# A wait ahead of every group of four scatter transfers in a mixture-of-experts block

### What does this kernel compute?

```python
x = L0_attn_x
x = x + 0.5 * ffn(layernorm(x), router_w, e_bias, gate_w, up_w, down_w, sh_gate_w, sh_up_w, sh_down_w)
x = x + attn(layernorm(x), ...)
x = x + 0.5 * ffn(layernorm(x), ...)

# ffn: 16 experts, each token goes to 4 of them; 2 shared halves for every token
tidx, tw = route(x, router_w, e_bias)               # 4 experts and 4 weights for a token
g = einsum('th,eih->tei', x, gate_w); u = einsum('th,eih->tei', x, up_w)
yo = einsum('tei,ehi->teh', silu(g) * u, down_w)
combine = zeros((T, E)).at[arange(T)[:, None], tidx].add(tw)
return einsum('te,teh->th', combine, yo) + shared_mlp(x)
```

### Which lines change?

In the loop over the blocks of a group, GpSimd waits ahead of every block but the first until all transfers of this group that were issued so far have landed. `nth` is 0 in the first expert block of the layer and 1 in the second, whose semaphores keep on counting; each transfer adds 16.

```diff
@@ -370,6 +370,8 @@
             if XG_OF[g] != g:
                 pool.wait_ge(xT_in_psum, at_event["routed", (XG_OF[g], RP[XG_OF[g]] - 1)] + 1)
             for b in range(GB[g]):
+                if b:
+                    pool.wait_ge(scattered[g], 16 * 4 * (GB[g] * nth + b))
                 scatter(g, b)
                 if g == 0 and b in (1, 2):
                     rstd_of(5 + b)
```

### Where does the old version spend its time?

One profiled execution on the slowest core, in us unless ns is written; L12 is line 12 of the kernel. 1 busy time (PEld: TensorE's weight loads), 2 busy tenths in 40 slices (PEclk: granted clock), 3 DMA queues, 4 the chain that ended last, 5 costly groups with the idle time before them and its releaser, 6 DMA issues. The chain is left out here.

```text
span 1631.1 us, 24033 instructions
## 1 busy us (share of the span) xinstructions
PE 1403.0 (86%) x7430; PEld 1202.1 (74%) x7430; DVE 909.7 (56%) x2136; ACT 713.6 (44%) x1168; POOL 933.7 (57%) x980
## 2 busy tenths in 40 slices
PE   6879999999915689999898999898597899999994
PEld 5768888888814577777676777776576788888883
DVE  5656323546446576777776666654476442255544
ACT  4323444444304455555555554543343344444430
POOL 2677237747455476676757575732147731774746
PEclk9989999999967689999999999999589899999997
DMA  9936557877342000010000000000712665787743
GB/s 374 387 132 228 190 201 256 276 241 260 113 158 94 1 1 27 13 40 14 27 14 28 14 27 1 27 19 9 290 54 104 217 221 176 262 258 251 259 147 123
DMA packets 90245, 225.46 MB, mean 138 GB/s; under 512 B 16640, under 2 KB 28928, under 8 KB 89216
## 3 DMA queue, kind: packets, MB, share of 16 engines
q1 hardware_dynamic: 65536, 156.64, 27.1%
q0 software_dynamic: 24576, 67.14, 12.4%
HBM read 114.67 MB, written 109.05 MB: 137 GB/s over the span
## 5 line engine op out<-in xcount | busy, mean ns | idle before, releaser
L362 POOL DMA_INDIRECT xg<-f_xn,f_rows x256 | 251.4, 982 | 225.3 <-PE f_xT_ps L762 105.2
L386 POOL DMA_INDIRECT f_gbuf<-yg,f_rows x256 | 265.1, 1036 | 145.4 <-issue 73.5
L794 PE MATMUL f_gu_ps<-f_wgu,f_xT 128*128 x1408 | 333.1, 379 | 0.0
L794 PEld LDWEIGHTS f_gu_ps<-f_wgu,f_xT 128*128 128x128 f32 x1408 | 253.8, 190 | 27.2
L825 PE MATMUL f_y_ps<-f_wd,f_hT 128*128 (+1 forms) x960 | 242.1, 380 | 10.5 <-DVE f_hT L621 10.5
L825 PEld LDWEIGHTS f_y_ps<-f_wd,f_hT 128*128 128x128 f32 x960 | 181.2, 190 | 39.8 <-issue 15.6
L613 DVE TENSOR_TENSOR f_h<-f_gu_ps,f_sg 128x256 f32<-128x256 f32 x176 | 74.4, 423 | 222.7 <-ACT f_sg L426 222.0
L413 ACT COPY f_xT<-f_xT_ps 128x512 f32<-128x512 f32 x232 | 135.8, 585 | 114.5 <-PE f_xT_ps L762 102.9
L639 DVE SCALAR_TENSOR_TENSOR f_xin<-f_gbuf,f_w,f_xin 128x256 f32<-128x256 f32 x256 | 124.2, 485 | 76.2 <-DMA f_gbuf<-yg,f_rows 69.3
L426 ACT ACTIVATE f_sg<-f_gu_ps 128x256 f32<-128x256 f32 x176 | 67.5, 383 | 201.2 <-PE f_gu_ps L794 199.0
L1476 DVE SCALAR_TENSOR_TENSOR at_xs<-at_raw,at_taps,at_xs 128x512 f32<-128x512 f32 x132 | 132.5, 1006 | 27.6 <-POOL at_xs L1195 23.7
(11 more groups left out here) (233 smaller groups left out, 2702.9 us busy)
## 6 DMA issues: line engine op xcount, KB each, us to landing
f_xq<-xg SPq DMA_DIRECT2D x88, 512.0 KB, 4.6
yg<-f_yo SPq DMA_DIRECT2D x176, 256.0 KB, 2.6
xg<-f_gbuf SPq DMA_DIRECT2D x32, 512.0 KB, 14.9
f_wgu<-in_gate_up SPq DMA_DIRECT2D x4, 1280.0 KB, 21.5
f_xin<-in_x SPq DMA_DIRECT2D x8, 512.0 KB, 7.1
xg<-f_xn,f_rows POOLq DMA_INDIRECT x256
f_gbuf<-yg,f_rows POOLq DMA_INDIRECT x256, 3.9
x<-f_xin SPq DMA_DIRECT2D x8, 512.0 KB, 4.4
```

The lines of the kernel that those rows point to most:

```text
L362: G.indirect_dma_start(xg[g], bass.IndirectOffsetOnAxis(ap=rows[g][:, b, k:k + 1], axis=0), xn[:, SUB * TILE0[g] + b, :], None, bounds_che ...
L386: G.indirect_dma_start(gbuf[:, n % GBUF, k, :], None, yg[g], bass.IndirectOffsetOnAxis(ap=rows[g][:, b, k:k + 1], axis=0), bounds_check=2 ...
L794: last = T.matmul(gu_ps[:, j % 2, s * 2 * P:(s + 1) * 2 * P], x_of(k, s, d), weight(wgu[:, :, d, :], experts[s]), start=(d == 0), stop=(d ...
```

### What were the times without the change?

| what | value |
|---|---|
| time, median of 3 (lowest to highest) | 1628.81 us (1627.84 to 1631.61) |
| the profiled execution's own time | 1632.83 us |
| its span in the trace | 1631.1 us |
| TensorE busy | 1403.0 us, 86% of the span |
| GpSimd busy | 933.7 us, 57% |
| VectorE busy | 909.7 us, 56% |
| scatter transfers (line 362) | 256 of them, 251.4 us busy, 982 ns mean |
| gather transfers (line 386) | 256 of them, 265.1 us busy, 1036 ns mean |
| chain that ended last, largest lines | gathers 5%, scatters 4%, gate/up matmuls 3% |

### What did the forecast say?

The prediction took GpSimd's sequence of indirect transfers as the chain bounding both expert blocks. Group 0's 27 us and group 2's 16 us made 43 us in the second block, 49 us in the first: 1629 + 92 = 1721 us, range 1700 to 1745.

### What happened to the run time?

Run time went up by 5.8%.

With the wait the kernel takes 1723.97 us (median of 8 runs, 1721.25 to 1727.41); the kernel before took 1629.66 us beside it (8 runs, 1625.52 to 1631.61). The ratio is 1.0584, 95% interval 1.0570 to 1.0598: 94.3 us slower. The profiled execution took 1724.4 us, with a span of 1722.6 us. That of before had taken 1632.83 us, 3.2 us more than its median, so differences between the two traces come out some 3 us short.

A forecast was written before the change was run, and what follows sets the result against it.

The forecast's parts named there:

- Where the waits count: Each expert block: group 0's 11 waits and group 2's 7 reach the path; group 1's 11 (29 us) cost nothing.
- What one wait costs: GpSimd's new wait per block of transfers: one exposed landing of 2.42 us plus some 0.2 us to wake, 2.6 us.
- The 2 us that the prediction took off there: Group 0: two small GpSimd powers for later tokens now run during a flight, lowering 29 us to 27 us.
- The first block's extra: Group 0 of the first expert block: landings longer among weight loads and fills, 6 us added to 43 us, giving 49 us.
- The slack: Group 2, ahead of the first gathers: some 2 us off the 18 us of seven waits, leaving 16 us.
- The way to the other side: GpSimd's issues: if open transfers hold them, a drained queue shortens them, cancelling the wait, about 1626 us; faster by over 0.2%: 2%.

### Why was the prediction right in the sum, and wrong in its terms?

The main cause of the 94.3 us is that GpSimd, which issues the scatters and gathers of an expert block in one sequence, lets the landing of every block pass with nothing else issued, in the two of its three groups of blocks (0, 1 and 2, of 12, 12 and 8 blocks) for which TensorE waits. With the waits in group 0 alone the kernel lost 51.5 us, in group 2 alone 46.0 us, in group 1 alone 1.2 us (ratio 1.0005, 0.9995 to 1.0015). With 52 of such waits but one block of four transfers always in flight it lost 1.3 us: the wait as such costs next to nothing.

**Where the waits count: right.** The prediction put group 0 and group 2 on the path and group 1 off it. TensorE's pause ahead of the first rows that come back from group 0 rose from 15.2 to 33.7 us in the second expert block; group 2's waits made the first gather late, VectorE stood 19.69 us at it and TensorE 17.59 us behind VectorE; group 1's waits, about 70 us in both blocks, were taken from pauses of 52 us each in which GpSimd waits for TensorE anyway.

**What one wait costs: wrong, in both directions.** The prediction used one price, 2.6 us, from a landing of 2.42 us that it counted from the end of the issue, plus 0.2 us for GpSimd to wake, which no row showed. But the trace counts a transfer from the start of its issue. The trace of before already had that: the last issue but one of group 0 starts at 1260.94 us and takes 0.97 us, the last starts 0.30 us later, at 1262.21 us, and that is where the 2.42 us begin. In the changed kernel the transfer at 1323.79 us shows 2.44 us, its issue ends at 1324.76 us, and GpSimd starts the next one at 1326.99 us. So 0.97 us of the landing lie under the issue, 1.47 us are left, 0.76 us go by until the next issue starts, and 0.30 us of the 2.23 us stood there before: 1.93 us a wait. Group 0 of the second block was to cost 27 us and cost 19.3 us. The 2 us that the prediction took off there, for two small GpSimd operations that now run during a landing, were right: ahead of the two issues behind them GpSimd stood 1.28 and 1.18 us instead of 2.2 to 2.4 us.

In group 2 the error runs the other way. In the second block its seven waits were to cost 16 us and cost 23.0 us, 3.2 us each without the usual 0.30 us, because landings there took 2.4 to 4.7 us. SyncE loads quads of 512 KB and stores 256 KB of results in the same stretch; in the second block's group 0, with no such traffic, they took 2.4 to 2.6 us. That the traffic makes them longer is read from where the long ones stand, not from a run that took the traffic away. The trace speaks for it within the group as well: the one landing of 2.44 us (issue at 1467.52 us) found the 16 DMA engines idle from 1468.2 to 1469.0 us, while they were at least half busy from 1451.3 us up to the landing, at 1454.1 us, of one of 3.79 us.

The Trainium skill, "DMA: Bandwidth & Descriptors", section "Anatomy of one DMA", puts about 2.0 us of fixed time and bytes / 436e3 on a transfer issued by GpSimd; for 128 x 1 KB that makes 2.3 us, an estimate, and the quiet landings of 2.43 to 2.56 us come out 0.1 to 0.3 us above it. It calls the fixed part about constant; six of the seven landings in group 2 took 3.3 to 4.7 us, and no run here shows whether the fixed part or the moving of the data grew there.

**The first block's extra: right in kind, too small.** The prediction added 6 us for group 0, whose early waits in the first block fall among weight loads and fills. The step was 28.4 us against 19.3 us in the second block, so 9 us; the first two waits, of 6.38 and 5.81 us against 2.31 and 1.28 us, make most of it. From 50 to 75 us, where they lie, the DMA engines moved 405 GB/s, nearly all of it SyncE's transfers (9.0 of 10.1 MB).

**The slack: there, and taken back by the clock.** The prediction took 2 us off each of group 2's terms, for work that TensorE still has when the gathers come late. In the second block the first gather was 23.0 us later by group 2's waits, and TensorE's idle time up to the gathers of group 1 rose by 18.7 us, so some 4 us were hidden behind its work. But after 17.59 us of idle time TensorE restarted at a granted clock of 0.50, the lower of its two levels (1.2 instead of 2.4 GHz): four matmuls of the down projection took 2.07 us, against 1.03 us undisturbed. From the first gather to those of group 1 the mean granted clock was 0.87, where it was 1.00 before, and the same 665 matmuls from group 2's scatter on took 5.2 us longer. The gathers of group 1 were 23.9 us later by group 2's waits, so nothing of the slack reached the sum. The clock is no main cause: TensorE's busy time rose by 10.6 us in all, from 1403.0 to 1413.6 us.

So group 0 was priced 7.7 us too high in the second block (27 against 19.3 us) and 4.6 us too high in the first (33 against 28.4 us), group 2 some 7 to 9 us too low in each (16 against 23.0 and 24.8 us), and the sum of 92 us met the 94.3 us partly by errors that cancel.

**The way to the other side.** The prediction named issues held up by open transfers, which a drained queue would shorten. The mean issue went from 982 to 978 ns: no such gain.

### What carries over to other kernels?

A wait for one's own transfers costs the landing, less the issue that it overlaps, plus the restart; price it from a row in which an engine is released by such a landing, and take the price from a stretch with the same traffic, since in the second block it ran from 1.9 us in group 0 to 3.2 us in group 2. Then ask of each place what waits for that engine next: about 70 us of waits were free in front of a pause, and 19 to 28 us a group were paid in full where the engine's next work starts a chain. If transfers must be held back, leave one block in flight: with four issues of 1.28 us between, the cost fell from 94.3 to 1.3 us.

### What did the runs show of the hardware?

- An indirect transfer of 128 rows of 1 KB to DRAM, issued by GpSimd, lands 2.43 to 2.56 us after the start of its issue where little else moves (the landings behind group 0's waits in the second block), and up to 7.4 us after it in the first expert block; an issue takes 0.97 us as a rule in both, and does not lengthen with what is still open (982 ns in the mean with the transfers left open, 978 ns with each block awaited).
- Little of these 2.44 us is the moving of data: the transfer issued at 1323.79 us has its issue done at 1324.76 us, the DMA engines are busy from about 1325.3 to 1325.7 us, and GpSimd is released by the landing at 1326.23 us.
- From the landing to the start of GpSimd's next indirect issue 0.76 us go by (1326.23 to 1326.99 us), more than the 0.30 us between two issues without a wait.
